# Low rank rows on four groups of 32 output rows inside the first step, reordered loads, and unread products ahead

## What was changed

The first loads are in a new order: TensorE's first product waits for four loads, and the constants' load comes ahead of the low rank weights. 32 products of ones, which nobody reads, stand ahead of that wait. The low rank rows are made inside step 0, after its value products; chunk q of each half goes to output rows 32q to 32q + 31, so that the sums, splits, turns and stores work on 128 rows of 512 columns in place of 32 rows of 2048. `stack_rows` keeps the two halves apart. `weights` is signalled without the rows. The route products come at the end of step 0, the stack products of step 1 after its first products.

```diff
-        b2, xw, xw_high, xw_low = (wide_kept[0:S, 2 * (DC + k) * HALF:2 * (DC + k + 1) * HALF] for k in range(4))
+        CHUNK = 512
+        QUARTERS = P // S
+        b2, xw, xw_high, xw_low = (wide_kept[:, 2 * DC * HALF + 2 * k * CHUNK:2 * DC * HALF + 2 * (k + 1) * CHUNK]
+                                   for k in range(4))
         xw_high, xw_low = xw_high.bitcast(F32R), xw_low.bitcast(F32R)
-        condT, aeT, z, ez, hs, h2 = (cut(pz[0], k * DC * S, S) for k in range(6))
+        condT, aeT, z, ez, hs = (cut(pz[0], k * DC * S, S) for k in range(5))
+        h2 = cut(wide_kept, 2 * DC * HALF + 8 * CHUNK, S)
...
-            "gate": [(condT, d["condT"]), (W1T, d["L0_cond_W1"]), (pr.cst[:, 0:P], d["cst"][:, 0:P]),
-                     (vecs[:], d["vecs"]), (w1, chunked(d["L0_cond2_w1"])), (W2T, d["L0_cond_W2"]),
+            "first": [(condT, d["condT"]), (W1T, d["L0_cond_W1"]), (pr.cst[:, 0:P], d["cst"][:, 0:P]),
+                      (vecs[:], d["vecs"])],
+            "gate": [(w1, chunked(d["L0_cond2_w1"])), (W2T, d["L0_cond_W2"]),
                      (pr.wroute[:], chunked(d["L0_ffn_router_weight"]))],
...
-            "added": [(b2, d["L0_cond2_b2"].broadcast_to([S, 2 * HALF]))],
-            **{f"layer{k}": [(w2[:, :, k * QUARTER:(k + 1) * QUARTER],
-                              chunked(d["L0_cond2_w2"])[:, :, k * QUARTER:(k + 1) * QUARTER])] for k in range(4)},
+            "added": [(b2[q * S:(q + 1) * S].rearrange("b (a n) -> b a n", a=2),
+                       d["L0_cond2_b2"].rearrange("o (a q n) -> o q a n", a=2, q=QUARTERS)[:, q]
+                       .broadcast_to([S, 2, CHUNK])) for q in range(QUARTERS)],
+            **{f"layer{side}": [(w2[:, :, k * QUARTER:(k + 1) * QUARTER],
+                                 chunked(d["L0_cond2_w2"])[:, :, k * QUARTER:(k + 1) * QUARTER])
+                                for k in (2 * side, 2 * side + 1)] for side in range(2)},
             "tables": [(pr.cst[:, P:], d["cst"][:, P:])],
...
-                        sp.dma_start(stack[u][0:STACK], pr.stacks[seq(k, u)]).then_inc(stack_in[u], 16)
...
-            for name in ("cond", "gate", "query", "value", "bias"):
+            for name in ("first", "cond", "gate", "query", "value", "bias", "tables"):
                 load(name)
             pipeline(step, -2, -1)
-            for name in ("added", "layer0", "layer1", "layer2", "layer3", "tables", "base", "rest"):
+            for name in ("layer0", "added", "layer1", "base", "rest"):
                 load(name)
             pipeline(step, -1, 0)
             for side, parts in enumerate(((xw_high, xw_high, xw_low), (xw_high, xw_low, xw_high))):
-                sp.wait_ge(xw_low_did, XW // 2 * (side + 1))
+                sp.wait_ge(xw_low_did, side + 1)
                 for k, part in enumerate(parts):
-                    sp.dma_start(pr.stacks[:, k * RANK:(k + 1) * RANK, side, :],
-                                 part[:, side * HALF:(side + 1) * HALF].bitcast(F32).rearrange("b (r n) -> b r n", r=RANK)
-                                 ).then_inc(stacked, 16)
+                    rows = pr.stacks[:, side, k * RANK:(k + 1) * RANK, :]
+                    sp.dma_start(rows.rearrange("b (q m) n -> q b (m n)", q=QUARTERS),
+                                 part[:, side * CHUNK:(side + 1) * CHUNK].bitcast(F32)).then_inc(stacked, 16)
             sp.wait_ge(stacked, 16 * 6)
...
-            wait_loads(pe, "gate")
+            pe.wait_ge(prepared, 1)
+            for _ in range(WARM):
+                t.matmul(ps[7][:, 0:P], pr.onesb[:], pr.onesb[:], start=True, stop=True)
+            wait_loads(pe, "first")
...
-            pe.wait_ge(*at("gelu"))
-            for i in range(XW):
-                if i == 1:
-                    pe.wait_ge(*at("route"))
-                if i % (XW // 4) == 0:
-                    wait_loads(pe, f"layer{i // (XW // 4)}")
-                if i >= 4:
-                    pe.wait_ge(xw_added, i - 3)
-                for ic in range(DC):
-                    ins = t.matmul(at_xw[i % 4][0:S, :], h2[:, ic, :], w2[:, ic, i * CHUNK:(i + 1) * CHUNK],
-                                   start=(ic == 0), stop=(ic == DC - 1))
-                ins.then_inc(pe_set, 1)
-
-            pe.wait_ge(xw_added, XW)
-            for b in range(RANK * DC):
-                ins = t.transpose(at_xwT[:, b * S:(b + 1) * S], xw[:, HALF + b * P:HALF + (b + 1) * P], pr.ident[0:S, 0:S])
-            ins.then_inc(folding, 1)
+
+            def stack_product():
+
+                pe.wait_ge(*at("gelu"))
+                pe.wait_ge(*at("route"))
+                for side in range(2):
+                    wait_loads(pe, f"layer{side}")
+                    for ic in range(DC):
+                        for q in range(QUARTERS):
+                            i = side * QUARTERS + q
+                            ins = t.matmul(at_xw[side][q * S:(q + 1) * S, :], h2[:, ic, :],
+                                           w2[:, ic, i * CHUNK:(i + 1) * CHUNK],
+                                           start=(ic == 0), stop=(ic == DC - 1), skip_group_check=True)
+                    ins.then_inc(pe_set, 1)
+
+            def stack_turns():
+
+                pe.wait_ge(xw_added, 2)
+                for b in range(CHUNK // P):
+                    ins = t.transpose(at_xwT[:, b * P:(b + 1) * P], xw[:, CHUNK + b * P:CHUNK + (b + 1) * P], pr.ident)
+                ins.then_inc(folding, 1)
 
             def route_products():
 
                 pe.wait_ge(folding, FOLDS["xwT"])
                 for r in range(RANK):
                     for c in range(DC):
-                        b = r * DC + c
+                        b = (r % 2 * DC + c) * QUARTERS + r // 2
...
+            def layer_products(k):
+
+                for u in places:
+                    pe.wait_ge(stack_in[u], 16 * k)
+                    if k == 1:
+                        pe.wait_ge(stack_blank, U1)
+                    after(pe, act_did["q"], k - 3, u)
+                    after(pe, dve_did["x1T"], k - 2, u)
+                    for c in range(DC):
+                        out = pc[u][:, c * D:(c + 1) * D]
+                        ins = t.matmul(out, stack[u][:, 0, c * P:(c + 1) * P].bitcast(F32R),
+                                       stack[u][:, 1, :].bitcast(F32R), start=True, stop=True)
+                    ins.then_inc(pe_did["layer"], 1)
+
             def step(k, has):
                 if k == 1:
                     fold_turns()
-                if has(k - 1):
-                    for u in places:
-                        pe.wait_ge(stack_in[u], 16 * k)
-                        if k == 1:
-                            pe.wait_ge(stack_blank, U1)
-                        after(pe, act_did["q"], k - 3, u)
-                        after(pe, dve_did["x1T"], k - 2, u)
-                        for c in range(DC):
-                            out = pc[u][:, c * D:(c + 1) * D]
-                            ins = t.matmul(out, stack[u][:, 0, c * P:(c + 1) * P].bitcast(F32R),
-                                           stack[u][:, 1, :].bitcast(F32R), start=True, stop=True)
-                        ins.then_inc(pe_did["layer"], 1)
+                if has(k - 1) and k > 1:
+                    layer_products(k)
...
                 if k == 1:
+                    layer_products(1)
                     fold_products()
...
+                if k == 0:
+                    stack_product()
...
                 if k == 0:
-                    route_products()
+                    stack_turns()
...
+                if k == 0:
+                    route_products()
...
                 if k == 0:
+                    for side in range(2):
+                        act.wait_ge(xw_added, side + 1)
+                        cols = slice(side * CHUNK, (side + 1) * CHUNK)
+                        a.copy(xw_high[:, cols], xw[:, cols]).then_inc(act_set, 1)
                     act.wait_ge(folding, FOLDS["C"])
...
             pipeline(step, -2, 0)
-            for i in range(XW):
-                act.wait_ge(xw_added, i + 1)
-                cols = slice(i * CHUNK, (i + 1) * CHUNK)
-                a.copy(xw_high[:, cols], xw[:, cols]).then_inc(act_set, 1)
             act.wait_ge(*at("weights"))
...
+                if k == 0:
+                    wait_loads(dve, "added")
+                    for side in range(2):
+                        cols = slice(side * CHUNK, (side + 1) * CHUNK)
+                        dve.wait_ge(*at("xw_in", side))
+                        v.tensor_tensor(xw[:, cols], at_xw[side][:], b2[:, cols], ALU.add).then_inc(xw_added, 1)
...
             splits(Wc, pr.Wc)
-            for i in range(XW):
-                cols = slice(i * CHUNK, (i + 1) * CHUNK)
-                if i == 0:
-                    wait_loads(dve, "added")
-                dve.wait_ge(*at("xw_in", i))
-                v.tensor_tensor(xw[:, cols], at_xw[i % 4][0:S, :], b2[:, cols], ALU.add).then_inc(xw_added, 1)
```

(24 more changed lines are left out.)

## The computation

```python
def cond(v, c, W1, b1, W2, b2):        # v (32, 256, 256), c (32, 256)
    h = silu(c @ W1.T + b1)
    gate = sigmoid(h @ W2.T + b2)[:, None, :]
    ...                                 # wavelet levels, each scaled by gate, and back
    return v + a
def attn(x, Wq, Wk, Wv, Wo):            # causal, scale 1/16
    ...
def cond2(x, c, base, w1, b1, w2, b2, ln_g, ln_b):
    h = gelu(layernorm(c, ln_g, ln_b) @ w1 + b1)
    xw = h @ w2 + b2                    # (32, 4096): the low rank rows
    x_a, x_b = split(xw, 2)             # each (32, 256, RANK=8)
    layer = base + einsum('bdr,bkr->bdk', x_a, x_b)
    return x + einsum('btc,bco->bto', x, layer)
def ffn(x, ...):                        # layer norm, grouped attention over the 32 sequences
    ...                                 # router, top 2 of 8 experts, capacity, two products, added back
x = x + attn(cond(x, c, ...), ...)
x = x + ffn(cond2(x, c, ...), ...)
```

## The kernel as it stood

| what | value |
|---|---|
| median of three runs | 1155.13 us (1151.75 to 1768.98) |
| profiled execution | span 1151.4 us |
| TensorE (PE) busy | 1086.0 us, 94% |
| VectorE (DVE) busy | 919.8 us, 80% |
| ScalarE (ACT) busy | 811.8 us, 71% |
| GpSimd (POOL) busy | 550.9 us, 48% |
| granted TensorE clock, 0 to 50 us | 1.00 |
| granted TensorE clock, 50 to 52 us and 52 to 54 us | 0.62 and 0.53 |

### Profiler output for the unedited kernel

How to read it: one execution, slowest core, us unless ns; L and a number is a source line. 1 busy time by engine, 2 the same in 40 slices (tenths; PEclk the granted TensorE clock), 3 DMA queues, 4 the chain that set the end, 5 groups by cost and what they waited for, 6 DMA issues and landing times.

```text
span 1151.4 us, 25041 instructions
## 1 busy us (share of the span) xinstructions
PE 1086.0 (94%) x8034; PEld 995.3 (86%) x8036; DVE 919.8 (80%) x2311; ACT 811.8 (71%) x1840; POOL 550.9 (48%) x504
## 2 busy tenths in 40 slices
PE   6899999999999889999999998899999999999995
PEld 4699999999999678888787776788999999999995
DVE  6767877877776569999999987998777777778772
ACT  2467776777776569888888887766757777777761
POOL 0021221212212223378887776488865646655556
PEclk9999999999999879999999999899999999999998
DMA  8532443533521203245445476478787878776754
GB/s 305 121 100 97 149 124 116 156 116 115 156 78 60 76 29 101 85 150 164 151 146 160 152 213 225 115 200 222 183 194 192 202 192 206 187 189 163 196 125 58
DMA packets 119019, 171.82 MB, mean 149 GB/s; under 512 B 14508, under 2 KB 90188, under 8 KB 118860
## 3 DMA queue, kind: packets, MB, share of 16 engines
q1 hardware_dynamic: 92300, 136.00, 37.7%
q0 software_dynamic: 26592, 34.24, 16.0%
HBM read 104.04 MB, written 67.97 MB: 149 GB/s over the span
## 4 chain that ended last, share of the span: by engine, by line
PE 33%; DVE 14%; issue 8%; ACT 4%; POOL 3%; DMA 3%; POOLq 0%; SPq 0%; ACTq 0%; DVEq 0%
PE gh L184 4%; PE gh L183 4%; PE gh L182 4%; PE gw L1547 3%; POOL out_rows L1465 2%; PE gw L182 2%; PE gw L183 2%; PE gw L184 2%; PE gv L184 2%; PE gv L182 2%; PE gv L183 2%; DVE gden L1976 2%; DMA out_rows<-y,row 2%; PE gs L1513 2%; PE gs L190 1%
## 5 line engine op out<-in xcount | busy, mean ns | idle before, releaser
L1465 POOL DMA_INDIRECT out_rows<-y,row x142 | 240.0, 1690 | 154.6 <-DVE y L2119 80.2
L182 PE MATMUL gh<-w2h,hh 128*128 128x256 f32 x568 | 161.8, 285 | 3.5 <-issue 2.6
L184 PE MATMUL gh<-w2h,hl 128*128 128x256 f32 x568 | 161.6, 285 | 0.0
L183 PE MATMUL gh<-w2l,hh 128*128 128x256 f32 x568 | 161.6, 285 | 0.0
L1659 ACT ACTIVATE xh<-gs,ln 128x512 fp32r<-128x512 f32 (+1 forms) x78 | 53.4, 736 | 112.0 <-PE gs L190 112.0
L1435 POOL DMA_INDIRECT slot_rows<-kept,slot x104 | 108.3, 1041 | 28.8 <-issue 28.8
L182 PEld LDWEIGHTS gh<-w2h,hh 128*128 128x128 f32 x568 | 109.8, 193 | 5.1 <-issue 4.0
L183 PEld LDWEIGHTS gh<-w2l,hh 128*128 128x128 f32 x568 | 109.8, 193 | 1.1
L184 PEld LDWEIGHTS gh<-w2h,hl 128*128 128x128 f32 x568 | 109.7, 193 | 0.0
L941 POOL TENSOR_TENSOR layer_low<-whole,layer_high 128x528 fp32r<-128x528 f32 x32 | 41.7, 1327 | 127.9 <-ACT layer_high L859 127.9
L2012 DVE TENSOR_TENSOR hl<-h,hh 128x512 fp32r<-128x512 f32 (+1 forms) x156 | 91.3, 636 | 6.9 <-ACT h L1680 4.8
(11 more groups left out here) (392 smaller groups left out, 3891.3 us busy)
## 6 DMA issues: line engine op xcount, KB each, us to landing
w1e<-in_moe_w SPq DMA_DIRECT2D x39, 512.0 KB, 6.1
w2e<-in_moe_w SPq DMA_DIRECT2D x39, 512.0 KB
xr<-slot_rows SPq DMA_DIRECT2D x32, 532.0 KB, 5.7
xg<-x_rows SPq DMA_DIRECT2D x62, 260.0 KB, 2.9
x_rows<-x SPq DMA_DIRECT2D x32, 264.0 KB, 2.9
xT<-in_xT SPq DMA_DIRECT2D x32, 256.0 KB, 2.7
x<-in_x SPq DMA_DIRECT2D x32, 256.0 KB, 3.4
out_rows<-res SPq DMA_DIRECT2D x64, 128.0 KB, 2.4
```

What stands on the lines that cost most here:

```text
L182: nc.tensor.matmul(out, at_a(ah), at_b(bh), start=first, stop=False, skip_group_check=True)
L183: nc.tensor.matmul(out, at_a(ah), at_b(bl), start=False, stop=False, skip_group_check=True)
L184: return nc.tensor.matmul(out, at_a(al), at_b(bh), start=False, stop=last, skip_group_check=True)
L1465: g.indirect_dma_start(out=out, out_offset=bass.IndirectOffsetOnAxis(ap=row[m % NR][:, t:t + 1], axis=0), in_=y[m % 2][:, t, :], in_offset ...
```

## Measured

Slower: a run takes 0.94% more time than it did.

The kernel with the change took 1162.39 us, the median of six runs (1158.65 to 1163.53); the kernel before took 1151.37 us over its six. One of those six (1768.98 us) was disturbed: the median counts it, the ratio doesn't, and the other five alone have a median of 1150.99 us. The ratio is 1.0094, with a 95% interval of 1.0062 to 1.0126: 7 to 15 us slower, within 2%, above the forecast range, where a gain was forecast. The profiled execution after has a span of 1156.9 us.

What follows compares the result with a forecast made beforehand. The prediction took almost the whole kernel as bound by TensorE, so only an earlier start of its steady stretch counts. The first step's 14 us lead shrinks to 6 us at stackC: 1155.1 - 6 = 1149 us, range 1143.5 to 1155.5.

Steps and rivals of the forecast that it cites:

- The first product starts about 3 us sooner: Opening: TensorE's first product, at 8.38 us before, waits for four loads in place of seven, saving about 3 us.
- The first step starts near 24 us: Opening: the first sequence step, no longer behind the low rank rows, starts near 24 us, not 37.84, 14 us earlier.
- The low rank products cost about 4 us side by side in place of 13.7: Inside the first step: products into four groups of output rows run side by side, about 4 us in place of 13.7.
- The strongest way to slower: First step: four groups don't overlap, 13.7 us stand whole, everything behind moves 10 us later: 1159 us; no separate chance given.
- The reload of the rows goes out near 46.5 us: Behind the first step's row stores: low parts end near 41 us, the rows' reload from memory comes near 46.5 us.
- The stackC load follows 5 us behind the reload: Load queue after the reload: stackC load near 51.5 us, its product near 54, about 6 us sooner than before.
- The kernel before takes 1155.1 us: Whole kernel: the starting time of 1155.1 us from which the forecast subtracts its 6 us gain.
- Every later step costs what it did: Sequence steps behind the second, which follows the stackC product: each later step's cost stays unchanged.
- The kernel gains 6 us: Whole kernel: the stackC product about 6 us sooner carries through to the end, 1155.1 - 6 = 1149 us.
- The unread products buy nothing: Opening: products ahead of the first load gain nothing, since the granted clock is full there already.

Runs made afterwards that it cites:

- the four experiments: Changed kernel with: stores over 128 outer rows, 1148.21 us; stores split into two outer rows, 1175.99; no unread products, 1166.81; 128 outer rows plus filled waits, 1148.35.

## Afterwards

### Why the prediction was wrong

The main cause of the slower kernel is the shape of the six stores that take the low rank rows to memory. The change put the rows on four groups of 32 partitions and wrote each store with those four groups as its outermost dimension. Such a store ran at 102 GB/s, a DMA share of 0.26, about four of sixteen engines, and the reload of the rows, the loads of x and the route rows all wait behind it. With a memory layout in which the stores run over 128 outer rows, and all else of the change kept, the kernel took 1148.2 us, 1.8 us less than the kernel before in the same series, where the changed kernel's 1162.4 us are 11.0 us more. With an outermost dimension of two the rate fell to 51 GB/s and the kernel took 1176.0 us, 26.0 us more than the kernel before.

The Trainium skill, in "DMA: Bandwidth & Descriptors", section "Why a DMA increments its semaphore by 16 and not by 1", states that a DMA runs on the largest number of engines up to 16 that divides the slowest dimension of both its patterns. That gives sixteen engines for 128 outer rows, four for four and two for two. The traces agree: shares of 0.93, 0.26 and 0.13, and 0.95 for the 32 outer rows of the kernel before.

Point by point:

- **The first product starts about 3 us sooner.** Right: 4.93 us in place of 8.38.
- **The first step starts near 24 us.** It started at 26.93 us in the changed kernel's profile and at 24.44 us in that of the kernel with spread stores (the one with 128 outer rows). The difference is the rate of the products ahead: in the former those of 256 columns took 634 ns until 20 us, in the latter 379 ns from 15.8 us. The code up to there is the same in both, so this difference is not the change's doing.
- **The low rank products cost about 4 us side by side in place of 13.7.** Right: 3.64 us, 3.8 times as fast. The Trainium skill, in "TensorE: Matmul & The Clock Gate", section "Part 3: Packing small matmuls — row/col tiling", gives 2.38 times for three groups of 32 output rows; here four groups gave 3.8.
- **The strongest way to slower was that the four groups don't overlap, which would have given 1159 us.** The time, 1162.4 us, came nearer to that number than to the forecast, but this was not the way: they did overlap.
- **The reload of the rows goes out near 46.5 us.** This is the step that failed. With the last low part put near 41 us, it gave 5.5 us from there to the reload, as in the kernel before, whose stores had 32 outer rows. The new pattern in the diff has four, and the step took 18.6 us. The reload went out at 63.06 us, 16.6 us later than forecast: 13.1 us of it from the stores and 3.5 us from the low parts, which ended at 44.49 us.
- **The stackC load follows 5 us behind the reload.** Also too short. It followed after 7.1 us in the changed kernel (63.06 to 70.19) and after 8.4 us with spread stores (48.24 to 56.64). In the latter the last route store was issued at 53.04 us, right behind the loads of x and xT, and the stackC load waited 3.6 us more; the DMA share was 1.00 from 52 to 54 us. Before the change this last wait was 1.8 us (52.09 to 53.89), at a share of 0.33. That the loads of x and xT hold the small route stores up is likely, but no run shows it.
- **The kernel before takes 1155.1 us.** That was the median of three runs, one of them the disturbed one. Over six runs it is 1151.4 us, so this term was 3.8 us too high; with it put right the forecast misses by 17 us, not by 13.
- **Every later step costs what it did.** Right: in both kernels 18.1 us from the second step's xT load to the next, and 21.3 us for the steps behind it.
- **The kernel gains 6 us.** It lost 11. Without the slow stores it is 1.8 us faster by medians, ratio 0.9981 (0.9957 to 1.0006), not clearly different from no change, so the forecast gain was too large even there. The stackC product was then 1.5 us earlier than in the kernel before (58.7 against 60.25), not 6; and a wait of 4.8 us ahead of it is followed by a granted clock of 0.50 until 66 us, TensorE's lower level of 1.2 GHz, where the kernel before had 1.00. By the second step's xT load the lead had turned into a lag of 1.7 us (71.90 against 70.19), and the second stage started 0.9 us sooner than before (400.9 against 401.8). With the waits filled with unread products it started at 400.6 us, but that filling held the stackC product up by 3 us. How much of the missing gain is the clock's stays open.
- **The unread products buy nothing, as the granted clock is full there.** The reason was wrong: the granted clock was recorded as 1.00, but the products of 256 columns ran at about half rate until 16 us before the change and until 20 us after it. Whether the unread products buy anything wasn't settled: the changed kernel without them took 1166.8 us, a ratio of 1.0117 to the kernel before against 1.0094 with them, and the intervals overlap.

### What to carry to other kernels

When a change turns the layout of a transfer, read its access pattern as well as its bytes. Here four or two outermost on the memory side alone held the stores to a share of 0.26 or 0.13, though 128 or 64 partitions stood on the other side. A layout that suits the partitions can leave a four outermost. In a profile this shows as a constant low DMA share while every engine waits; here 0.26 over 12 us. And a product that is moved off the critical path moves the round trip through memory behind it too: price that chain, with what stands behind it on the queue, from the last value to the reload.

### What the runs showed that was not expected

- The rate of a store by its outermost dimension: 102 GB/s with four, 51 GB/s with two, about 310 GB/s with 128, the last in pieces of 1 KB. A full share is not a full rate: the stores of the kernel before, from 32 partitions in pieces of 1 KB, had a share of 0.95 from 38 to 42 us and moved 183 GB/s.
- In the first 16 to 20 us the granted clock's column shows 1.00 in five of the six kernels while the products run at about half rate. The views of tile pb, one line of each kernel, before and after (duration in ns, least, median and greatest):

```profile
L620 PE MATMUL pb<-nrm,x x8: 378/380/463, 17.3 to 18.9; 128*128 128x256 f32 x8
```

```profile
L629 PE MATMUL pb<-nrm,x x8: 634/634/774, 16.5 to 19.7; 128*128 128x256 f32 x8
```

  The same eight products took 380 ns each before and 634 ns after (1.97 and 3.76 us for the eight, as they overlap), at nearly the same time of the kernel, in stretches that both show a granted clock of 1.00. In the four experiments they took 379 ns. Only in the kernel with 128 outer rows does the column show the lower level there: 0.50 from 10 to 14 us. Its eight products of 256 columns just ahead (from 11.59 us) took 3.60 us together, and the same eight took 3.76 us in the changed kernel and 3.60 us in the kernel before, at a recorded 1.00. So the product's own duration says more there than the column.
- The second stage took 268.3 us in three kernels (the changed one and those with 128 and with two outer rows) and 274.0 to 274.3 us in the other three, though its code is the same in all six. The longer form has a granted clock of 0.50 for some 10 us near its start. As each kernel has one profile, no run shows whether one kernel has both lengths in turn. Two single profiles can so differ by 6 us far from the change; here this hid half of the loss in the spans.
